# Narrow attention tiles: the mask is added on TensorE, and VectorE reads the scores from PSUM

### What does this kernel compute?

```python
B, T, D_MODEL, H, HKV, MB, LW = 2, 4096, 2048, 16, 4, 64, 1024
remote = T - LW
pool = lambda a: jnp.concatenate([a[:, :, :remote].reshape(Bq, HKV, nblk, MB, a.shape[-1]).mean(axis=3), a[:, :, remote:]], axis=2)
...
mask = k_pos[None, :] <= pos[:, None]
scores = jnp.where(mask[None, None], scores, NEG_INF)
probs = jax.nn.softmax(scores, axis=-1)
out = jnp.einsum('bhqk,bhkd->bhqd', probs, v2)
...
h = jnp.square(jax.nn.relu(jnp.einsum('bsh,hi->bsi', residuals, up_w)))
shared_out = jnp.einsum('bsi,ih->bsh', h, down_w)
```

### What does the change do?

The mask's table now holds 0 where a key is seen and -1e30 where it is not, 64 columns for a tile, and lies in SBUF as bf16. For each head TensorE leaves the score product open and adds a product of the identity (128x128) and the tile's mask (49 columns) to it. VectorE's minimum is gone; its maximum and its difference read the scores in PSUM. The banks are given back by the difference (s_nb), no longer by the minimum (s_na). The mask's load moves from SyncE's queue at tile 20 to GpSimd's queue, which converts to bf16, right ahead of the wide mask and wo; its wait moves from VectorE to TensorE, ahead of the first score product.

```diff
-    nmask = np.full((128, 6, NKEY), NEG, np.float32)
+    nmask = np.full((128, 6, 64), NEG, np.float32)
...
-            nmask[:, j, :NPOOL][kend[None, :] <= q] = 3e38
-            nmask[:, j, NPOOL][pos[4 * j] < MBK - 1] = 3e38
+            nmask[:, j, :NPOOL][kend[None, :] <= q] = 0.0
+            nmask[:, j, NPOOL][pos[4 * j] < MBK - 1] = 0.0
...
-        nmk, vsc, lsb, sv16 = own("nmk", 6 * NKEY, F32), own("vsc", 1, F32), own("lsb", H, F32), own("sv16", H, F32)
+        nmk, vsc, lsb, sv16 = own("nmk", 6 * 64, BF16), own("vsc", 1, F32), own("lsb", H, F32), own("sv16", H, F32)
...
                 if t == 20:
-                    e.dma_start(out=nmk[:], in_=IN['nmask']).then_inc(d_nm, 16)
                     e.dma_start(out=wgf[:], in_=IN['wg'].rearrange("k p c -> p k c")).then_inc(d_wg, 16)
...
             wait_norm(e, NT - 1)
+            e.dma_start(out=nmk[:], in_=IN['nmask']).then_inc(d_nm, 16)
             e.dma_start(out=wmk, in_=IN['wmask']).then_inc(d_wm, 16)
...
             for a in range(6 + 3):
                 if a < 6:
                     u = a
+                    if u == 0:
+                        e.wait_ge(d_nm, 16)
                     if u >= 2:
-                        e.wait_ge(s_na, u - 1)
+                        e.wait_ge(s_nb, u - 1)
                     for m in range(8):
                         for half in range(2):
                             ps = slice(64 * half, 64 * half + 64)
-                            op = e.matmul(pv(1024 * (u % 2) + 512 * half + 64 * m, NKEY),
-                                          QTv[ps, m, 128 * u:128 * u + 128],
-                                          KT2[ps, m // 4, LW:LW + NKEY], start=True, stop=True)
+                            e.matmul(pv(1024 * (u % 2) + 512 * half + 64 * m, NKEY),
+                                     QTv[ps, m, 128 * u:128 * u + 128],
+                                     KT2[ps, m // 4, LW:LW + NKEY], start=True, stop=False)
+                            op = e.matmul(pv(1024 * (u % 2) + 512 * half + 64 * m, NKEY), identb[:],
+                                          nmk[:, 64 * u:64 * u + NKEY], start=False, stop=True)
                     op.then_inc(s_ns)
...
-            e.wait_ge(s_na, 6)
+            e.wait_ge(s_nb, 6)
...
-            e.wait_ge(d_nm, 16)
             for a in range(6 + 1):
...
                     e.wait_ge(s_ns, u + 1)
                     if u >= 2:
                         e.wait_ge(s_np, u - 1)
-                    e.tensor_tensor(
-                        out=sN[u % 2], in0=pv(1024 * (u % 2), 1024).rearrange("p (h c) -> p h c", h=H)[:, :, 0:NKEY],
-                        in1=nmk[:, NKEY * u:NKEY * (u + 1)].unsqueeze(1).broadcast_to([128, H, NKEY]),
-                        op=ALU.min).then_inc(s_na)
-                    e.wait_ge(s_na, u + 1)
-                    e.tensor_reduce(out=nx, in_=sN[u % 2], axis=AX.X, op=ALU.max).then_inc(s_nx)
+                    sc = pv(1024 * (u % 2), 1024).rearrange("p (h c) -> p h c", h=H)[:, :, 0:NKEY]
+                    e.tensor_reduce(out=nx, in_=sc, axis=AX.X, op=ALU.max).then_inc(s_nx)
                     e.wait_ge(s_nx, u + 1)
-                    e.tensor_tensor(out=sN[u % 2], in0=sN[u % 2], in1=nx.unsqueeze(2).broadcast_to([128, H, NKEY]),
+                    e.tensor_tensor(out=sN[u % 2], in0=sc, in1=nx.unsqueeze(2).broadcast_to([128, H, NKEY]),
                                     op=ALU.subtract).then_inc(s_nb)
```

More of the change, by code:

```diff
@@ L134, in host_core_inputs @@
         qtc=rows(cos, own), qts=rows(spm, own), ktc=rows(cos, local), kts=rows(spm, local),
-        nmask=np.ascontiguousarray(nmask.reshape(128, 6 * NKEY)),
+        nmask=np.ascontiguousarray(nmask.reshape(128, 6 * 64)),
         wmask=np.ascontiguousarray(wmask.reshape(128, 1024)))
@@ L158, in build_program @@
         ("qtc", [128, 128]), ("qts", [128, 256]), ("ktc", [128, 128]), ("kts", [128, 256]),
-        ("nmask", [128, 6 * NKEY]), ("wmask", [128, 1024]),
+        ("nmask", [128, 6 * 64]), ("wmask", [128, 1024]),
         ("gammab", [128, D]), ("betab", [128, D]),
@@ L266, in build_program @@
                                                sem("s_vm"), sem("s_vme"))
-        s_ns, s_na, s_nx, s_nb, s_np, s_nsum, s_nr, s_nn = (
-            sem("s_ns"), sem("s_na"), sem("s_nx"), sem("s_nb"), sem("s_np"), sem("s_nsum"), sem("s_nr"),
+        s_ns, s_nx, s_nb, s_np, s_nsum, s_nr, s_nn = (
+            sem("s_ns"), sem("s_nx"), sem("s_nb"), sem("s_np"), sem("s_nsum"), sem("s_nr"),
             sem("s_nn"))
```

### What did one profiled run look like?

How to read it: one execution, slowest core, us unless ns; L and a number is a source line. 1 busy time by engine, 2 the same in 40 slices (tenths; PEclk the granted TensorE clock), 3 DMA queues, 4 the chain that set the end, 5 groups by cost and what they waited for, 6 DMA issues and landing times.

```text
span 1502.1 us, 21198 instructions; the slowest of 8 cores (1493.6 to 1502.1 us)
## 1 busy us (share of the span) xinstructions
PE 1330.7 (89%) x7883; PEld 645.5 (43%) x7883; DVE 562.6 (37%) x895; ACT 349.7 (23%) x646; POOL 225.6 (15%) x193
## 2 busy tenths in 40 slices
PE   2267895599989999999999999999999999999993
PEld 1134473244554444444444444444444444444441
DVE  6647803698862000132032042042142132142187
ACT  4547623445662111100100100100100100100132
POOL 1022402043343000000000000000000000000067
PEclk9999977699989999999999999999999999999997
DMA  9978305822316983913904804804804805801167
GB/s 238 277 210 241 130 3 146 142 84 86 113 58 92 163 125 52 156 18 53 158 15 59 151 14 66 145 14 71 142 13 78 138 10 80 141 4 31 42 209 238
DMA packets 45523, 157.90 MB, mean 105 GB/s; under 512 B 5360, under 2 KB 16240, under 8 KB 38000
## 3 DMA queue, kind: packets, MB, share of 16 engines
q0 software_dynamic: 31696, 86.72, 36.1%
q1 hardware_dynamic: 13728, 69.83, 13.9%
HBM read 226.48 MB, written 16.78 MB: 162 GB/s over the span
## 4 chain that ended last, share of the span: by engine, by line
PE 76%; DMA 8%; DVE 6%; issue 5%; ACT 4%; POOL 0%; DVEq 0%; POOLq 0%; ACTq 0%; SPq 0%
PE PSA L853 28%; PE PSA L838 28%; PE PSA L580 6%; PE PSA L604 5%; DMA arena<-xb 3%; PE PSA L530 2%; DMA arena<-we 2%; DMA arena<-wu 2%; DMA arena<-wq 2%; PE PSA L661 1%; PE PSA L523 1%; PE PSA L597 1%; PE PSA L569 1%; PE PSA L756 1%; ACT arena L1257 1%
## 5 line engine op out<-in xcount | busy, mean ns | idle before, releaser
L853 PE MATMUL PSA<-arena 128*128 128x512 bf16 x2048 | 445.0, 379 | 6.1 <-DVE arena L1046 4.8
L838 PE MATMUL PSA<-arena 128*128 128x512 bf16 x2048 | 444.0, 379 | 2.1 <-ACT arena L1123 1.1
L853 PEld LDWEIGHTS PSA<-arena 128*128 128x128 bf16 x2048 | 199.9, 98 | 249.9 <-issue 11.0
L838 PEld LDWEIGHTS PSA<-arena 128*128 128x128 bf16 x2048 | 200.0, 98 | 245.0 <-issue 4.7
L1057 DVE TENSOR_TENSOR arena<-PSA,arena 128x512 f32<-128x512 f32 x256 | 176.8, 690 | 231.1 <-PE PSA L853 230.9
L1257 ACT ACTIVATE arena<-PSA 128x1024 bf16<-128x1024 f32 x64 | 65.6, 1024 | 771.9 <-PE PSA L838 771.9
L1046 DVE TENSOR_TENSOR arena<-arena 128x1024 bf16<-128x1024 bf16 x64 | 44.3, 692 | 502.8 <-ACT arena L1257 502.8
L604 PE MATMUL PSA<-arena 128*128 128x512 bf16 x384 | 101.9, 393 | 16.9 <-DMA arena<-wq 13.7
L580 PE MATMUL PSA<-arena 128*128 128x512 bf16 x512 | 111.3, 379 | 3.2 <-DMA arena<-we 3.2
L499 POOL DMA_DIRECT2D arena<-wu x59 | 31.4, 533 | 431.4 <-PE PSA L838 431.4
L866 DVE BATCH_NORM_STATS2 stat<-arena 128x6 f32<-128x512 f32 x128 | 78.9, 679 | 24.2 <-DMA arena<-xb 24.0
(11 more groups left out here) (129 smaller groups left out, 967.5 us busy)
## 6 DMA issues: line engine op xcount, KB each, us to landing
arena<-xb SPq DMA_DIRECT2D x40, 1024.0 KB, 9.1
arena<-wu POOLq DMA_DIRECT2D x64, 512.0 KB, 14.1
arena<-wd POOLq DMA_DIRECT2D x8, 4096.0 KB, 30.5
arena<-we POOLq DMA_DIRECT2D x4, 2048.0 KB, 27.2
x1sp<-arena SPq DMA_DIRECT2D x8, 1024.0 KB, 4.2
arena<-x1sp SPq DMA_DIRECT2D x8, 1024.0 KB, 7.7
out<-arena SPq DMA_DIRECT2D x14, 512.0 KB, 4.5
arena<-wq POOLq DMA_DIRECT2D x8, 512.0 KB, 14.4
```

Source lines behind the costliest of these rows:

```text
L838: op = e.matmul(pv(512 * pb, 512), wub[m % NWU][:, k, :], xn2Tv[:, k, 512 * seg:512 * (seg + 1)], start=(k == 0), stop=(k == KD - 1))
L853: op = e.matmul(pv(512 * (4 + c), 512), hv[:, k, 128 * tt:128 * (tt + 1)], wdb[g % 2][:, k, 512 * c:512 * (c + 1)], start=(k == 0), stop=( ...
```

### How long did it take before?

| | |
|---|---|
| time, median of 3 runs | 1503.41 us (1502.72 to 1504.56) |
| profiled execution, its own time | 1503.68 us |
| its span on the slowest core (core 2) | 1502.1 us |
| span of core 0 | 1501.2 us |
| shortest span (core 6) | 1493.6 us |
| TensorE busy, VectorE busy, core 2 | 89%, 37% |
| first score product to first wide product, core 2 | 250.1 to 288.6 us |
| the same, core 0 | 254.0 to 292.4 us |
| granted TensorE clock from 256 to 284 us, core 2 | 0.50 |
| wide mask, core 2: issued, time to landing | 243.7 us, 8.8 us |

### What was predicted before the run?

VectorE was taken to bound the narrow stage: 6.4 - 1 - 1.5 = 3.9 us saved, but wo limits core 2 to about 3.7 and core 0 to about 1, so some 2 us earlier: 1501.3 us, range 1498.0 to 1504.5.

### Faster or slower?

New time over old: 1.009, so slower.

The changed kernel is slower: 1515.9 us median against 1504.4 us for the kernel before beside it, ratio 1.009, 95% interval 1.0066 to 1.0113; the medians are 11.5 us apart. All ratios leave out the runs in a slower state, which the kernel before shows too, and the 1.009 holds one run of 1528.85 us, without which it would be about 1.007. The forecast was 1501.3 us.

What follows compares the result with a forecast made beforehand.

Steps and rivals of the forecast that it cites:

- The step that failed: Narrow stage: twice as many score products, alternating with a full-height weight load, put about 1 us ahead of VectorE's first tile.
- the forecast for VectorE: Narrow stage: VectorE sets the pace and ends 6.4 - 1 - 1.5 = 3.9 us earlier.
- 6.4 us for the minima: Narrow stage, VectorE: each minimum costs 1.07 us, six of them 6.4 us, which the change removes.
- 1.5 us of waiting: Ahead of the first score product: wait allowed for the mask, requested six and a half us before it.
- The 1 us by which the mask was to delay wo: Load queue before the wide stage: the mask goes ahead of wo and should delay it by about 1 us.
- the two passes kept 0.97 us: Narrow stage, VectorE: the two remaining passes were expected to keep their length when they read PSUM.
- wo does cap the gain: Start of wide stage: it also waits for wo, so core 2 gains about 3.7 us, core 0 only about 1.
- the 2 us that were forecast for the change itself: Whole kernel: core 0 then sets the end, some 2 us earlier.
- core 0, with the latest wo, would set the end: End of kernel: core 0, 0.9 us shorter than core 2 before, gains only about 1 us and ends last.
- The warning of the prediction: Start of wide stage: mask over 6 us late, and wo with it, gives about 1507 us; slower had chance 0.09.
- an earlier start in full: Wide stage to the end: core 2 gains about 3.7 us, core 0 about 1, taken as gains in time.

### Why was the prediction wrong?

**The main cause of the loss.** On TensorE each head's mask product (128 rows) was put right behind its score product (64 rows), so that the height changed 31 times within a tile's 32 products. Products then started 0.153 us apart, and a tile's 32 took 4.9 us; with the 16 mask products first and the 16 score products after them the same 32 took 1.2 us. TensorE so set the pace of the narrow stage, at up to 6.34 us a tile, where VectorE needed 4.28 with the products grouped. The stage took 46.0 us, against 38.4 before and 33.0 to 33.3 with the products grouped. The order alone takes the loss away: alternating, the kernel took 1.009 of the time before (1.0066 to 1.0113); grouped, 1.0003 (0.9993 to 1.0013).

It is the change of height, and none of the other properties of the pair that were tried: not the number of products, not the 128-row weight load of the mask product (the grouped products keep both), not the writing to the same columns. With the mask products cut to the 64 rows of their score products (which leaves half of each head's queries unmasked), still alternating and still adding to what the score had just written, products started some 0.02 us apart and the kernel took 1.0007 of the time before. The page "TensorEngine Tiling (Array Packing)" of the Trainium skill, section Key Properties, says that changing the tiling mode drains TensorE; by that rule each of these changes would empty the engine. The traces agree that a change costs time, 0.153 us a product with a change before each and 0.02 to 0.05 us without; that the engine is empty in between they do not show.

**The step that failed.** The prediction held that twice as many products, alternating with a full-height weight load, would put about 1 us once ahead of VectorE's first tile, and left TensorE out of the following tiles, since it waited for VectorE there. Both the price and the overlap were wrong. (The 32 score products of 0.85 us from which it started were those of two tiles; a tile had 16 products and now has 32.) The true term stood in every tile: 4.9 us where the grouped products need 1.2. On core 6 VectorE's first maximum came 5.06 us after the first product, with the products grouped 1.38, and from its first to its sixth maximum 28.65 us passed instead of 19.43: 3.7 and 9.2 us, together the 12.9 us by which the stage was longer than with the products grouped (46.0 against 33.2, in the mean of the cores). With the products grouped the forecast for VectorE nearly holds: the stage is 5.2 us shorter than before, where 6.4 us for the minima less 1 us for the added products makes 5.4. The price was to be read in the trace of the kernel before, whose wide stage alternates the two heights as well. Here is TensorE's timeline there, core 2, with a granted clock of 1.00 from 298.8 to 299.6 us:

```profile
296.98 1.90 PE L530 MATMUL PSA<-arena 128*128 128x512 bf16 x8
298.82 0.39 PE L756 MATMUL PSA<-arena 64*128 64x512 bf16 x1
299.13 0.39 PE L758 MATMUL PSA<-arena,identb 128*128 128x512 bf16 x1
299.46 0.19 PE L759 MATMUL PSA<-arena 64*128 64x48 bf16 x1
```

Eight 512-column products of one height (L530) start (1.90 - 0.39) / 7 = 0.216 us apart. A score product of 64 rows, the mask product of 128 rows behind it (L758) and the next score (L759) start 0.31 and 0.33 us after the product ahead of them, although that streams the same 512 columns. Each change of height costs 0.1 us there. The other work of TensorE in a narrow tile, its transposes and its value products, stands in the same trace:

```profile
264.86 1.01 PE L720 MATMUL PSA<-identb,arena 128*128 128x128 bf16 x8 [3.89 <-DVE arena L997]
265.80 0.65 PE L734 MATMUL PSA<-arena 64*64 64x256 bf16 x8
```

An estimate from these rows would have been enough: some 32 changes make 3.2 us a tile; with 0.85 us, which 32 score products took before, 1.01 us for the transposes and 0.65 us for the value products, TensorE comes to 5.7 us, above VectorE's 4.28 and above the 5.35 us of a tile before. Measured were up to 6.34 us.

**The late mask.** The prediction allowed 1.5 us of waiting, because the mask is asked for about 6.4 us ahead of the first score and the wide mask, in that place before, took 8.8 us on core 2. These two numbers already make 2.4 us, and on the other seven cores of the same trace the wide mask took 9.8 to 12.0 us. The mask landed 8.6 to 11.8 us after it was asked for, TensorE waited 3.5 to 7.0 us for it (5.6 us on the slowest core), and the first score started 3.7 us later in the mean of the cores (255.4 against 251.7 us). So this term was mis-sized too. The 1 us by which the mask was to delay wo did not show: wo landed 38.2 to 41.2 us after it was asked for, 38.7 to 42.0 before. With the mask loaded at tile 20 and the products left alternating the kernel took 1.0056 of the time before (1.0036 to 1.0076): the products have the larger share in the loss. (With the products grouped, moving the load took the ratio from 1.0003 to 0.9988.) What the wait alone is worth is the difference of 1.009 and 1.0056, and the two intervals overlap, so its size in the time is not settled.

**What held.** Each minimum was worth 1.07 us on VectorE, and the two passes kept 0.97 us when they read PSUM: with the products grouped a tile fell from 5.35 to 4.28 us. And wo does cap the gain. With the products grouped and the mask early, the wide stage started 3.9 us earlier in the mean and waited for wo on six of eight cores; the time was 0.9988 of the one before (0.9978 to 0.9998), about 1.8 us less. That is close to the 2 us that were forecast for the change itself, but the 1.5 us of waiting for the mask are not in that kernel, so the agreement of the numbers is in part luck. That core 0, with the latest wo, would set the end was no property of the core: over the runs of the kernel before, each of the eight cores came last at least once, and with the products grouped and the mask early core 0 did not wait for wo at all.

**The warning of the prediction.** It named a mask that lands over 6 us late as the way to end slower. TensorE did wait over 6 us for the mask on two of the eight cores, but wo was not late with it, and the slower time came mainly from the products, which the warning does not name.

**What a shorter stage gives back.** With the products grouped and the mask late, the wide stage started 1.1 us earlier in the mean than before (289.0 against 290.1 us), and the time stayed the same. With the mask early as well it started 3.9 us earlier, and the time fell by 1.8 us. The prediction had counted an earlier start in full. A part may be lost to a later wait: with the products grouped and the mask late TensorE waited up to 3.0 us for the next expert weights (we), in the kernel before up to 3.2 us, and in the changed kernel, which came later, not at all. This was read from one profiled execution of each, and not tried by itself.

### What carries over to other kernels?

Before a product is put between others on TensorE, compare the rows that its operands use: a product of 128 rows between products of 64 rows cost about 0.1 us on both sides here, so group the products by height, or cut the added product to the same rows. The price of a change is read from any place in the old trace where the two heights meet, from the starts of neighbouring products and not from their busy time. An engine that only waits in the old profile needs a sum of its own for the new one, per tile, before it is left out; and a load that is moved to a later queue is priced by its landing on all cores, at the place where its new waiter stands.

### What did the runs show of the hardware that was not expected?

In the changed kernel TensorE was recorded busy for 29.82 of 30 us between 260 and 290 us on core 6, with 49-column products of alternating heights for the most part, and its granted clock stayed at 0.50, the 1.2 GHz level; between 300 and 320 us, with the 512-column products of the wide stage, it was 0.84 in the mean. The clock does not explain the loss, since it was 0.50 in the same stage of the kernel before and, from 260 to 290 us, of the kernel with grouped products.
